# Another order for the same instructions of a two-block transformer kernel: DMA transfers in line of issue, own offsets for the first and the last batch

## The chip, the cores and the metric

The kernel runs on one core of a Trainium2 chip. The metric is the device time of one launch in microseconds (us). The core's engines each have an instruction stream of their own and work it off in order: TensorE (PE in the profile, its weight loads PEld), VectorE (DVE), ScalarE (ACT), GpSimd (POOL), and SyncE (SP), which here issues nearly all DMA transfers. An instruction waits on semaphores that other engines or landed transfers raise; everything behind it on its engine waits with it.

## The reference: what is computed

Four sequences of 256 tokens with 512 features pass through two blocks, each an attention and a feed-forward part with residuals:

```
x = x + attn_a(layernorm(x))     # 32 heads of 16, clip, layer norm on q and k, ALiBi, causal softmax
x = x + ffn(layernorm(x))        # base product, plus 8 experts of rank 16, the best 2 of them per token
x = x + attn_b(layernorm(x))     # 32 heads of 16, biases on q, k and v, causal softmax
x = x + ffn(layernorm(x))
```

All is float32 in and out.

## The kernel before

**Tiling and stages.** One sequence in one block is a stage (`g`, 0 to 7): stages 0 to 3 are the four sequences in the first block, 4 to 7 the same in the second. In the text "batch" means a stage. A stage has two tiles of 128 tokens (`t`). Its steps have names that recur below:

- `x_load` brings the tokens, `ln1_stats`, `ln1_power`, `ln1_norm` normalise, `xt` transposes on TensorE, `xt_high` and `xt_low` split the result into a high and a low part. `qkv` are the projections; each product is done as three matmuls of such parts (L656, L657, L658; in stage 0 as one, L679).
- `qkv_out`, `qk_power`, `qk_norm`, `turn` and `lift` (stages 0 to 3) finish q and k; `piece_high`, `piece_rest`, `piece_mid` and `piece_low` cut them into three bf16 pieces.
- `expand` (SP, L625) and in stage 0 `expand_k` (ACT, L858) copy the pieces by DMA into the rows of `qt` and `kt`: two halves of the heads, q and k each, six DMAs of 128 KB for each. There is one `qt` and one `kt`, so a half may be overwritten only when the stage before has done its `st` steps on it (L622).
- `s` (PE, L720 and L721) makes one head's scores, `s_max` (DVE, L1178) its row maxima; there are two banks, so `s` of a head waits for `s_max` of the head two before. `peak_pieces`, `peak_turn`, `peak_copy` and `peak_rows` bring the maxima of eight heads as rows into `qt`.
- `st` (PE, L739 and L741) makes the transposed scores of two heads less their maxima, `exp` (ACT, L955) the exponentials, `mask` (POOL, L1076) the causal zeroes, `pv` (PE, L765) the product with v, `o_copy`, `o_turn` and `o_norm` the division. `st` of a pair waits for `exp` of the pair before, as there is one pair of banks.
- `at`, `wo`, `ln2_*`, `x2t`, `h`, `route_*`, `hwt`, `ffn` and `ffn_low` are the output projection, the second layer norm, the gate, the experts and the feed-forward product; `y_store` writes the stage's result. `w_load`, `w_high` and `w_low` bring and split weights, for the second block in the middle of the run.

**What sets the order.** The order on every engine is worked out when the program is built. `work` lists some 2,500 steps with engine, length and what each waits for. `order_of_work` plays them through: whenever an engine is free, it takes among the steps that are ready (the next of each kind) the one with the lowest rank. A rank is a due time: the length of the chain from the step to the end, taken negative, plus an offset by the kind of step from the table `SHIFT`, whose second number is multiplied by the stage number. The engines' streams then hold the steps in the order found, with the semaphore waits that the data need. The times of `work` are the planner's own: on the chip an engine does not choose, it waits for the next in its stream. Steps that take a bank of the products (`ps_mm`, two banks) or the transposes' bank (`ps_tr`) wait for whoever had it before in that order.

**Transfers in the planner.** A DMA issue is a step on SP or ACT; its landing is a second step, `land_` and the name, on an imagined engine `moves` that does one transfer at a time, with lengths from `TRANSFER`. Before the change `moves` chooses by rank as the engines do, with offsets of its own in `SHIFT`.

The functions that the change touches, with the profile's line numbers:

Of the kernel before, what the change touches and what calls it, by code (L numbers as in the profile page):

```python
# [36 lines left out]
STAGES = 2 * NB  # L37
# [7 lines left out]
GH = H // NG  # L45
# [11 lines left out]
TAKEN_BY = {"wo_out": "wo", "ffn_out": "ffn", "h_out": "h", "qkv_out": "qkv", "piece_rest": "qkv"}  # L57
PRODUCTS = ("qkv", "wo", "ffn", "ffn_low", "h")
# [3 lines left out]
SHIFT = dict(at=(-249.5, 0.47), at_high=(-254.3, 0.25), at_low=(-15.4, -0.16), exp=(-163.7, -1.57),  # L62
             expand=(183.3, 0), expand_k=(-250.2, 0), ffn=(11.5, 0), ffn_low=(-29.9, 4.98), ffn_out=(127.5, 0),
             h=(19.2, -0.91), h_out=(-10.1, 0), hwt=(-204.7, 0), hwt_high=(120.5, 0.7), hwt_low=(389, 1.34),
             land_expand=(-29.1, -0.93), land_expand_k=(39.1, 0), land_w_load=(-14.3, 2.46),
             land_x2_load=(79.9, -0.27), land_x_load=(41.9, -0.79), land_y_store=(-33.8, 0), lift=(-140.3, 1.62),
             ln1_norm=(283.2, -0.03), ln1_power=(274.6, 0.81), ln1_stats=(551.2, -0.23), ln2_norm=(-107.4, -0.93),
             ln2_power=(139.3, 0.11), ln2_stats=(-99.4, 0.02), mask=(-51.8, -1.8), o_copy=(15.3, 0.28),
             o_norm=(-10.5, 0.97), o_turn=(-199.5, 0), peak_copy=(595.1, 1.39), peak_pieces=(-54.4, -1.2),
             peak_rows=(-27.6, 0), peak_turn=(-113.8, 0.06), piece_high=(-267.5, -0.3), piece_low=(-163.5, -1.99),  # L70
             piece_mid=(203.4, -1.25), piece_rest=(-184.7, -0.39), pv=(9.1, 0.17), qk_norm=(238.4, 0),
             qk_power=(21.1, 0.69), qkv=(10.6, -0.55), qkv_out=(-10.4, -3.95), route_exp=(-279.5, -2.22),
             route_max=(-22.9, 0), route_rank=(-427.8, 1.18), route_weight=(-478.6, 0), s=(0.7, 0),
             s_max=(-482.3, -1.05), small_constants=(-332.7, -0.81), st=(-18.3, 0.09), turn=(-66.3, -0.65),
# [179 lines left out]
def order_of_work(shift=SHIFT, load=LOAD):  # L254
# [33 lines left out]
    for k in steps:  # L288
        first, apart = shift.get(k[0], (0.0, 0.0))
        rank[k] += first + apart * (k[1] if len(k) > 2 else 0)  # L290
# [4 lines left out]
    while len(order) < len(steps):  # L295
        moved = True
        while moved:
            moved = False
            for engine in kinds:
# [3 lines left out]
                for kind in kinds[engine]:  # L303
# [8 lines left out]
                    if best is None or rank[k] < best[0]:  # L312
                        best = (rank[k], k)
# [1085 lines left out]
```

How the kernel before makes its waits and increments, by code:

```python
        def wait_tr_free(eng, step):  # L510
            if tr_no[step] >= 1:
                prev = tr_units[tr_no[step] - 1]
                eng.wait_ge(*reads_done[prev[0]](*prev[1:]))
# [1 line left out]
        def wait_mm_free(eng, step):  # L515
            if mm_no[step] >= 2:
                prev = mm_units[mm_no[step] - 2]
                eng.wait_ge(*reads_done[prev[0]](*prev[1:]))
# [65 lines left out]
            def w_load(n):  # L584
                if n >= N_QKV_A:
                    sp.wait_ge(*low_done(n - STAGED))
                if N_QKV_A <= n < N_QKV_A + STAGED:
                    sp.wait_ge(S["qkv_done"], qkv_no(0, NT - 1, (n - STAGED) // KC))
                sp.dma_start(pieces[n][1], pieces[n][0])\
                    .then_inc(piece_in[n] if n < N_QKV_A else stage_in[slot_of(n)], 16)
# [4 lines left out]
            def x_load(g):  # L595
                sp.wait_ge(S["xt_done"], v_tile(g - 1, 1))
                if g >= NB:
                    sp.wait_ge(S["y_stored"], 16 * NT * (g - NB + 1))
                sp.dma_start(xa[:, :, :], source(g)).then_inc(S["xa_in"], 16)
# [1 line left out]
            def x2_load(g):  # L602
                if g == STAGES - 1:
                    sp.wait_ge(S["xt_done"], v_tile(g, 1))
                elif g:
                    sp.wait_ge(S["y_stored"], 16 * NT * g)
                else:
                    sp.wait_ge(S["turned"], 4 * NT)
                sp.dma_start(sums(g)[:, :, :], source(g)).then_inc(x2_landed(g)[0], 16)
# [250 lines left out]
            def w_high(n):  # L861
                act.wait_ge(*landed(n))
                if N_LOW <= n < N_QKV_B:
```

## Time and profile before

| | us |
|---|---|
| median of 3 runs | 519.67 |
| lowest and highest | 517.86, 520.49 |
| profiled execution, its time | 518.45 |
| its span, first to last instruction | 516.5 |

| engine | busy, us | share of the span |
|---|---|---|
| TensorE matmul | 475.1 | 92% |
| VectorE | 364.1 | 71% |
| GpSimd | 270.8 | 52% |
| ScalarE | 266.1 | 52% |

Durations come from the one profiled execution. A matmul's end is modelled, and neighbouring matmuls overlap in the record, so a stretch where TensorE shows as busy is not one in which it does as much as it could.

### The profile page before, as it was taken

To read this page: it belongs to the slowest core of one execution; us is meant where nothing else is said; L and a number is where in the kernel's file an instruction comes from. 1 tells how busy PE (TensorE), PEld (TensorE's weight loads), DVE (VectorE), ACT (ScalarE), POOL (GpSimd) and SP (SyncE) were. 2 spreads that over 40 slices of the span, in tenths; PEclk is the share of its full clock that TensorE was granted. 3 is DMA by queue.
4 is the path that set the end of the run, shared out by engine and by line. 5 is a ranking of instruction groups with operands and counts; after the bars stand their busy time and mean duration, and the time that the engine had idled before them with its cause. 6 is when DMAs were issued, how large, how long until landed. Compare 5 with 4: busy or idle time off the path is not lost.

```text
span 516.5 us, 11408 instructions
## 1 busy us (share of the span) xinstructions
PE 475.1 (92%) x3784; PEld 346.9 (67%) x3784; DVE 364.1 (71%) x1553; ACT 266.1 (52%) x490; POOL 270.8 (52%) x513
## 2 busy tenths in 40 slices
PE   3999588889999999899999999999999999999876
PEld 1447354447767777678867777878687878776554
DVE  3655499276956989689948894769667874886234
ACT  5574367726763587554654565336533554255420
POOL 4596658525761585426832583556535652764230
PEclk9999798899999999999999999999999999999979
DMA  8929841440036301983055205321424041700001
GB/s 266 180 76 253 207 124 45 124 125 3 2 92 195 85 3 44 243 224 65 5 148 163 69 3 146 112 75 43 125 80 126 3 108 59 205 3 24 22 0 41
DMA packets 42850, 50.57 MB, mean 98 GB/s; under 512 B 6141, under 2 KB 31485, under 8 KB 42749
## 3 DMA queue, kind: packets, MB, share of 16 engines
q1 hardware_dynamic: 39432, 47.89, 33.6%
q10 hardware_dynamic: 3360, 1.97, 1.7%
q8 instruction: 30, 0.49, 0.4%
q14 instruction: 28, 0.22, 0.1%
HBM read 20.08 MB, written 4.19 MB: 47 GB/s over the span
## 4 chain that ended last, share of the span: by engine, by line
PE 62%; DVE 17%; POOL 6%; DMA 6%; issue 3%; ACT 3%; ACTq 1%; SPq 0%; POOLq 0%; DVEq 0%
PE ps_mm L656 11%; PE ps_mm L657 10%; PE ps_mm L658 10%; PE ps_pv L765 8%; DVE masked L1178 6%; PE ps_st L739 5%; PE ps_s L721 3%; PE ps_tr L663 3%; DMA xa<-x 2%; PE ps_s L720 2%; PE ps_st L741 2%; DMA kt<-pieces_t 2%; PE ps_pv L663 2%; DVE wq_l L1107 2%; PE ps_mm L812 1%
## 5 line engine op out<-in xcount | busy, mean ns | idle before, releaser
L1178 DVE CUSTOM_DVE_ANT_0 masked<-ps_s,cbf 128x128 f32<-128x128 f32 (+1 forms) x512 | 153.4, 352 | 23.2 <-PE ps_s L721 22.5
L955 ACT ACTIVATE pt<-ps_st 128x768 f32<-128x768 f32 x128 | 103.6, 810 | 69.3 <-PE ps_st L741 55.9
L1076 POOL TENSOR_SCALAR_AFFINE_SELECT pt<-pt 128x512 f32<-128x512 f32 x128 | 82.7, 649 | 100.7 <-ACT pt L955 100.5
L720 PE MATMUL ps_s<-kt,qt 109*128 109x128 bf16 x256 | 54.5, 226 | 11.0 <-DVE pm L1178 6.3
L721 PE MATMUL ps_s<-kt,qt 109*128 109x256 bf16 x256 | 63.7, 276 | 0.0
L765 PE MATMUL ps_pv<-pt,v 128*17 128x256 f32 (+1 forms) x1024 | 54.9, 333 | 5.2 <-DVE on L1195 3.3
L739 PE MATMUL ps_st<-qt,kt 112*128 112x256 bf16 x256 | 57.9, 280 | 1.7 <-ACT pt L955 1.4
L741 PE MATMUL ps_st<-qt,kt 112*128 112x128 bf16 x256 | 49.8, 221 | 0.0
L656 PE MATMUL ps_mm<-wq_h,xt_h 128*128 128x512 f32 x104 | 48.2, 463 | 0.0
L720 PEld LDWEIGHTS ps_s<-kt,qt 109*128 109x128 bf16 x256 | 24.7, 98 | 31.3 <-DVE pm L1178 18.4
L765 PEld LDWEIGHTS ps_pv<-pt,v 128*17 128x17 f32 x1024 | 24.1, 97 | 31.3 <-issue 13.0
L1178 DVE DVE_READ_ACCUMULATOR2_ANT pm<- 128x1 f32 x512 | 42.3, 83 | 0.0
L657 PE MATMUL ps_mm<-wq_l,xt_h 128*128 128x512 f32 x104 | 42.0, 403 | 0.0
L658 PE MATMUL ps_mm<-wq_h,xt_l 128*128 128x512 f32 x104 | 41.7, 401 | 0.0
L964 ACT ACTIVATE ot<-ps_pv 128x256 f32<-128x256 f32 x64 | 24.5, 383 | 31.9 <-PE ps_pv L765 31.3
L656 PE MATMUL ps_mm<-xt_h,wq_h 128*128 128x256 f32 x128 | 40.3, 315 | 0.0
L739 PEld LDWEIGHTS ps_st<-qt,kt 112*128 112x128 bf16 x256 | 25.0, 98 | 21.9 <-issue 14.1
L1190 DVE RECIPROCAL rc<-ps_pv 128x8 f32<-128x8 f32 x64 | 13.0, 204 | 37.0 <-PE ps_pv L663 36.9
L1051 POOL TENSOR_TENSOR pieces_t<-rest,pieces_t 128x512 bf16<-128x512 f32 x32 | 37.6, 1174 | 2.7
L657 PE MATMUL ps_mm<-xt_l,wq_h 128*128 128x256 f32 x128 | 36.0, 281 | 0.0
L658 PE MATMUL ps_mm<-xt_h,wq_l 128*128 128x256 f32 x128 | 35.9, 280 | 0.0
L1047 POOL CAST pieces_t<-rest 128x512 bf16<-128x512 f32 x32 | 20.3, 633 | 20.6 <-DVE rest L1160 18.1
(145 smaller groups left out, 1172.6 us busy)
## 6 DMA issues: line engine op xcount, KB each, us to landing
qt<-pieces_t SPq DMA_DIRECT2D x96, 128.0 KB
kt<-pieces_t SPq DMA_DIRECT2D x84, 128.0 KB
stage<-wqkv SPq DMA_DIRECT2D x18, 256.0 KB, 4.2
xa<-mid SPq DMA_DIRECT2D x5, 512.0 KB, 5.0
xa<-x SPq DMA_DIRECT2D x4, 512.0 KB, 7.4
stage<-wout SPq DMA_DIRECT2D x8, 256.0 KB, 4.4
x<-x SPq DMA_DIRECT2D x4, 512.0 KB, 4.2
mid<-x SPq DMA_DIRECT2D x8, 256.0 KB, 2.6
```

The lines of the kernel that those rows point to most:

```text
L656: pe.matmul(dst, a_h(c), b_h(c), start=start, stop=False)
L657: pe.matmul(dst, a_h(c), b_l(c), start=False, stop=False)
L658: return pe.matmul(dst, a_l(c), b_h(c), start=False, stop=stop)
L720: pe.matmul(bank[:, 0:P], qt[0:PEAK, h, 0:P], kt[0:PEAK, h, 0:P], start=True, stop=True)
L721: pe.matmul(bank[:, P:3 * P], qt[0:PEAK, h, P:2 * P], kt[0:PEAK, h, :], start=True, stop=True)\
L739: pe.matmul(bank[:, 0:3 * P].rearrange("p (b q) -> p b q", b=3)[:, 0:3:2, :], kt[0:ROWS, h, 0:P], qt[0:ROWS, h, :].rearrange("p (b q) -> p ...
L741: ins = pe.matmul(bank[:, P:2 * P], kt[0:ROWS, h, P:2 * P], qt[0:ROWS, h, P:2 * P], start=True, stop=True)
L765: ins = pe.matmul(ps_pv[32 * j:32 * j + HD + 1, cols], v[:, g % 2, part, h, :], rhs, start=part == 0, stop=part == 1, skip_group_check=Tru ...
L955: nc.scalar.activation(pt[:, p % PT_RING, :, :], ps_st[:, :].rearrange("p (e f) -> p e f", e=2)[:, :, 0:SEQ + P], ACT.Exp, scale=HD ** -0. ...
L1051: nc.gpsimd.tensor_tensor(part(pieces_t[:, u, 2, :, :], g, t), rest_of(g, u), part(pieces_t[:, u, 1, :, :], g, t), ALU.subtract)\
L1076: nc.gpsimd.affine_select(out=w, in_=w, compare_op=ALU.is_ge, fill=0.0, base=0, pattern=[[0, 4], [1, P]], channel_multiplier=-1).then_inc( ...
L1178: ins = nc.vector.tensor_tensor_reduce(masked[:, h % 2, part], bank[:, part], cbf[:, 3 * P - keys:3 * P], 1.0, -3.0e38, ALU.add, ALU.max, ...
```

## The change

No instruction is added or removed; the planner is changed, and so the order in which each engine meets its steps. Four edits do it: `moves` takes transfers in the order in which they were issued (`came`), and the `land_` offsets go; an entry of `SHIFT` may have a third number, added in stage 0, and a fourth, added in stage 7; `x_load`, `x2_load` and the once-a-stage router steps (`SINGLE`) now get the numbers that go by stage too; and the planner's length of `s_max` goes from 0.56 to 0.61. All offsets have new values.

```diff
--- before.py
+++ after.py
@@ -55,27 +55,33 @@
 
 SWITCH = 0.09
 TAKEN_BY = {"wo_out": "wo", "ffn_out": "ffn", "h_out": "h", "qkv_out": "qkv", "piece_rest": "qkv"}
+SINGLE = ("route_max", "route_exp", "route_rank", "route_weight", "hwt", "hwt_high", "hwt_low", "x_load", "x2_load")
 PRODUCTS = ("qkv", "wo", "ffn", "ffn_low", "h")
 LOAD = dict(PE=1.5, DVE=1.5)
 TRANSFER = dict(w_load=(0.8, 2.4), x_load=(1.5, 2.4), x2_load=(1.5, 2.4), y_store=(0.8, 1.8), expand=(2.6, 0.6),
                 expand_k=(2.6, 0.6))
-SHIFT = dict(at=(-249.5, 0.47), at_high=(-254.3, 0.25), at_low=(-15.4, -0.16), exp=(-163.7, -1.57),
-             expand=(183.3, 0), expand_k=(-250.2, 0), ffn=(11.5, 0), ffn_low=(-29.9, 4.98), ffn_out=(127.5, 0),
-             h=(19.2, -0.91), h_out=(-10.1, 0), hwt=(-204.7, 0), hwt_high=(120.5, 0.7), hwt_low=(389, 1.34),
-             land_expand=(-29.1, -0.93), land_expand_k=(39.1, 0), land_w_load=(-14.3, 2.46),
-             land_x2_load=(79.9, -0.27), land_x_load=(41.9, -0.79), land_y_store=(-33.8, 0), lift=(-140.3, 1.62),
-             ln1_norm=(283.2, -0.03), ln1_power=(274.6, 0.81), ln1_stats=(551.2, -0.23), ln2_norm=(-107.4, -0.93),
-             ln2_power=(139.3, 0.11), ln2_stats=(-99.4, 0.02), mask=(-51.8, -1.8), o_copy=(15.3, 0.28),
-             o_norm=(-10.5, 0.97), o_turn=(-199.5, 0), peak_copy=(595.1, 1.39), peak_pieces=(-54.4, -1.2),
-             peak_rows=(-27.6, 0), peak_turn=(-113.8, 0.06), piece_high=(-267.5, -0.3), piece_low=(-163.5, -1.99),
-             piece_mid=(203.4, -1.25), piece_rest=(-184.7, -0.39), pv=(9.1, 0.17), qk_norm=(238.4, 0),
-             qk_power=(21.1, 0.69), qkv=(10.6, -0.55), qkv_out=(-10.4, -3.95), route_exp=(-279.5, -2.22),
-             route_max=(-22.9, 0), route_rank=(-427.8, 1.18), route_weight=(-478.6, 0), s=(0.7, 0),
-             s_max=(-482.3, -1.05), small_constants=(-332.7, -0.81), st=(-18.3, 0.09), turn=(-66.3, -0.65),
-             w_high=(-349.8, -0.09), w_load=(-87.9, 0), w_low=(80.5, 0.43), w_low_pool=(57.7, 0), wo=(-20.1, 0.47),
-             wo_out=(-25.9, 0.88), x2_bias=(-117.2, 0), x2_load=(187.6, 0.05), x2_plus=(-82.6, 0), x2t=(-104, 0),
-             x2t_high=(165.7, -0.43), x2t_low=(-225.2, -2.14), x_load=(-17.8, -1), xt=(-29.9, -3.14),
-             xt_high=(-19.4, -1.1), xt_low=(-86.2, -1.24), y_store=(-89.6, -0.71))
+SHIFT = dict(at=(-258.1, 0, 38.9, -3.4), at_high=(-221.9, 0.35, 8.4, 6.5), at_low=(90, 3.4, 0.6),
+             exp=(-158.8, 2.48, -0.3, -1.4), expand=(307.5, 0.05, 17.2, -2.7), expand_k=(-130.2, -0.53, -7.4, 4.7),
+             ffn=(11.5, 0.14, 0, 11.8), ffn_low=(-12.4, 3.88, -2.1, -5.6), ffn_out=(109,),
+             h=(17.5, 0.5, -7.3, -44.8), h_out=(1.2, 0, -1.4), hwt=(-128.1, 0.78, 1.9),
+             hwt_high=(296.8, 1.17, 35.9, 20.2), hwt_low=(338.4, 0.3, 22.2, -16.5), lift=(-28.9, -1.05, -25.3, 14),
+             ln1_norm=(303.6, 0, 27.7, -5), ln1_power=(168.1, 0, -2.6, 0.7), ln1_stats=(689.2, 0, -6.6, 4.6),
+             ln2_norm=(-82.7, 0, -7.4, 9.6), ln2_power=(218.2, -2, 0, -2.5), ln2_stats=(-42, -1.34, 0.2),
+             mask=(-137.1, 0.51, -1, 1), o_copy=(-27.9, 0, 18, 5.6), o_norm=(-38, 0.41, 0, 19.7), o_turn=(-152.9,),
+             peak_copy=(603.2, -2.36, 33, 7), peak_pieces=(-62.8, 0, -5.6, 6.5),
+             peak_rows=(103.1, -1.11, -11.4, -16.1), peak_turn=(-146.8, -0.49, 4.4, 2.2),
+             piece_high=(-201.8, -1.03, 0, 46.3), piece_low=(-186.4, 0, -5.1, -23.9),
+             piece_mid=(252, 0.43, 2.7, 12.9), piece_rest=(-90.5, 1.63, 19.9, 4.3), pv=(-7.9, -1.52, 0, 0.8),
+             qk_norm=(312.3, -0.15, -12.9, -3.1), qk_power=(110.9, -2.29, 0.1), qkv=(7.7, 0.34, 1.1, -1.5),
+             qkv_out=(89.9, 0.26, 9.5, -26.9), route_exp=(-333.5, 2.8, 28.5, 12), route_max=(-4.2, -1.31, 0, -0.5),
+             route_rank=(-410.3, 0, 29, -0.8), route_weight=(-485.8, 0.81, 11.9, 3.4), s=(-18.6, 0.19, 11, -4.6),
+             s_max=(-446.8, 0.46, 0, -17), small_constants=(-301.9, -0.81), st=(-23.1, 0.96, 1.8, -0.4),
+             turn=(-109.5, -1.47, 30.8, 2.7), w_high=(-227.6, -0.09), w_load=(-157,), w_low=(236.3, 0.43),
+             w_low_pool=(-54,), wo=(-25.8, 0.15, -9.4, 14.8), wo_out=(5.5, -0.35, -0.1, -6.5),
+             x2_bias=(-138.5, 0.78, -1.7, -2.4), x2_load=(211.8, -0.67, 11.4, 5.5),
+             x2_plus=(-171.3, 0.26, 6, -10.3), x2t=(-42.3, -0.3, 32.3, -3.9), x2t_high=(129.4, 2.11, 1.2, 8.4),
+             x2t_low=(-254.7, -1.44, 9.9, 11.3), x_load=(123.2, 1.74, -8.5, -13.1), xt=(-25.4, -5.38, 6.7, -4.1),
+             xt_high=(-41.8, 0, -12.5, 2.3), xt_low=(-113.3, -0.15, -7.1, 5.5), y_store=(-146.3, -0.44, 46.6, 13.3))
 
 
 def on_vector(n):
@@ -181,7 +187,7 @@
                 add("s", (g, h), "PE", 0.18, ([] if g or h else [("small_constants", 0)]) +
                     [("s_max", g, h - 2) if p else ("s_max", b, H - 2 + h), spread(g, p // PAIRS, 0),
                      spread(g, p // PAIRS, 1)])
-                add("s_max", (g, h), "DVE", 0.56, [("s", g, h), ("peak_pieces", b, h // GH)])
+                add("s_max", (g, h), "DVE", 0.61, [("s", g, h), ("peak_pieces", b, h // GH)])
             add("st", (g, p), "PE", 0.38, [("peak_rows", g, p // 4), ("exp", g, p - 1) if p else ("exp", b, NP - 1)])
             add("exp", (g, p), "ACT", 0.83,
                 [("st", g, p), ("pv", g, (p - PT_RING) // 2) if p >= PT_RING else ("pv", b, (NP + p - PT_RING) // 2)])
@@ -286,12 +292,15 @@
         rank[k] = min([-length] + [rank[u] - handed for u in users[k]] +
                       ([rank[following[k]] - length] if k in following else []))
     for k in steps:
-        first, apart = shift.get(k[0], (0.0, 0.0))
-        rank[k] += first + apart * (k[1] if len(k) > 2 else 0)
+        first, apart, begin, end = (*shift.get(k[0], ()), 0, 0, 0, 0)[:4]
+        rank[k] += first
+        if len(k) > 2 or k[0] in SINGLE:
+            rank[k] += apart * k[1] + (begin if k[1] == 0 else end if k[1] == STAGES - 1 else 0)
     head = {kind: 0 for kind in queue}
     free = {e: 0.0 for e in kinds}
     banks, turns_free, units, given, products = 2, True, {}, set(), True
     order, events, now = [], [], 0.0
+    came = {}
     while len(order) < len(steps):
         moved = True
         while moved:
@@ -309,8 +318,9 @@
                         continue
                     if take == "products" and len(units) >= banks and len(units) - banks not in given:
                         continue
-                    if best is None or rank[k] < best[0]:
-                        best = (rank[k], k)
+                    place = came.get(k, 0.0) if engine == "moves" else rank[k]
+                    if best is None or place < best[0]:
+                        best = (place, k)
                 if best:
                     k = best[1]
                     length, take = steps[k][1], steps[k][3]
@@ -347,6 +357,7 @@
                     other = steps[u][0] != steps[k][0] or steps[k][0] in ("SP", "queue")
                     if other and (steps[u][0] == "PE") == to_tensor:
                         needs[u] -= 1
+                        came[u] = now
     return order, now
 
 
```

## Rows read from the trace of the kernel before

**Rows 1.** The page: busy time, and the span in 40 slices (tenths).
```profile
PE 475.1 (92%) x3784; PEld 346.9 (67%) x3784; DVE 364.1 (71%) x1553; ACT 266.1 (52%) x490; POOL 270.8 (52%) x513
...
PE   3999588889999999899999999999999999999876
...
DVE  3655499276956989689948894769667874886234
...
PEclk9999798899999999999999999999999999999979
```

**Rows 2.** Windows: stretch and its length, busy time by engine, granted clock, DMA.
```profile
8.00:57.00 49.00, 42.51 (x144) 24.99 (x145) 26.55 (x48) 28.77 (x55) 35.23 (x52) 0.99 0.84 197
57.00:117.00 60.00, 49.74 (x380) 29.41 (x378) 42.49 (x220) 33.28 (x65) 32.94 (x69) 0.87 0.40 112
117.00:481.00 364.00, 358.14 (x3114) 275.43 (x3112) 278.97 (x1245) 193.25 (x355) 192.95 (x371) 1.00 0.31 87
481.00:517.00 36.00, 24.70 (x152) 17.08 (x150) 13.12 (x34) 8.21 (x14) 7.11 (x12) 0.90 0.06 22
```

**Rows 3.** Windows inside the first batch's attention, same columns (PE, PEld, DVE, ACT, POOL).
```profile
57.00:63.00 6.00, 6.00 (x22) 4.05 (x20) 3.12 (x18) 1.92 (x5) 4.65 (x9) 0.54 0.73 184
63.00:85.00 22.00, 17.47 (x133) 11.03 (x131) 20.71 (x99) 14.68 (x33) 13.51 (x31) 1.00 0.35 109
85.00:94.00 9.00, 7.76 (x64) 3.80 (x62) 6.61 (x36) 5.91 (x10) 8.14 (x17) 0.62 0.01 3
94.00:113.00 19.00, 14.86 (x161) 7.71 (x157) 10.62 (x62) 10.50 (x18) 6.64 (x14) 1.00 0.51 140
113.00:117.00 4.00, 3.65 (x11) 2.81 (x10) 1.43 (x9) 0.27 (x1) 0.00 (x0) 0.59 0.48 134
```

**Rows 4.** Timeline of TensorE, 56 to 67 us: start, length, instruction, idle before it.
```profile
56.58 0.26 PE L720 MATMUL ps_s<-kt,qt 109*128 109x128 bf16 x1 [4.47 <-DMA kt<-pieces_t]
...
58.03 0.63 PE L658 MATMUL ps_mm<-wq_h,xt_l 128*128 128x512 f32 x1
...
59.74 0.33 PE L720 MATMUL ps_s<-kt,qt 109*128 109x128 bf16 x1
...
61.36 0.33 PE L720 MATMUL ps_s<-kt,qt 109*128 109x128 bf16 x1
...
62.54 0.40 PE L658 MATMUL ps_mm<-wq_h,xt_l 128*128 128x512 f32 x1
...
65.95 0.23 PE L720 MATMUL ps_s<-kt,qt 109*128 109x128 bf16 x1 [0.23 <-DVE pm L1178]
...
66.51 0.23 PE L720 MATMUL ps_s<-kt,qt 109*128 109x128 bf16 x1 [0.22 <-DVE pm L1178]
```

**Rows 5.** The chain that ended last: start, length, what, around the first scores.
```profile
46.33 10.12 DMA kt<-pieces_t
```

**Rows 6.** Timeline of ScalarE, 100 to 107 us: the first batch's last four exponentials.
```profile
101.60 0.81 ACT L955 ACTIVATE pt<-ps_st 128x768 f32<-128x768 f32 x1 [0.60 <-PE ps_st L741]
...
103.08 0.81 ACT L955 ACTIVATE pt<-ps_st 128x768 f32<-128x768 f32 x1
...
104.49 0.81 ACT L955 ACTIVATE pt<-ps_st 128x768 f32<-128x768 f32 x1 [0.59 <-PE ps_st L741]
...
106.13 0.81 ACT L955 ACTIVATE pt<-ps_st 128x768 f32<-128x768 f32 x1 [0.19 <-PE ps_st L741]
```

**Rows 7.** Waits of TensorE, 117 to 481 us: total, times, longest.
```profile
PE ps_pv L765 <- DVE on L1195: 2.6, 4, 1.4
PE ps_s L720 <- DVE pm L1178: 1.2, 4, 0.6
```

**Rows 8.** Waits of SyncE's queue over the span: total, times, longest.
```profile
SPq L622 <- PE ps_st L741: 128.6, 10, 26.8
SPq L616 <- DVE x L1283: 66.0, 10, 24.7
```

**Rows 9.** Timeline of SyncE's queue: a store and the next expansion, twice.
```profile
374.32 8.53 SPq L616 DMA_DIRECT2D out<-x  x2
384.64 0.38 SPq L610 DMA_DIRECT2D x<-mid  x1
386.92 3.79 SPq L625 DMA_DIRECT2D qt<-pieces_t  x6
...
429.44 8.20 SPq L616 DMA_DIRECT2D out<-x  x2
439.33 0.38 SPq L610 DMA_DIRECT2D x<-mid  x1
439.75 1.24 SPq L610 DMA_DIRECT2D xa<-mid  x1
442.03 3.77 SPq L625 DMA_DIRECT2D qt<-pieces_t  x6
```

**Rows 10.** Timeline of TensorE, the end: idle before the last batch's steps.
```profile
487.52 0.85 PE L765 MATMUL ps_pv<-pt,v 128*17 128x256 f32 x16 [1.10 <-POOL pt L1076]
...
492.47 0.79 PE L656 MATMUL ps_mm<-wo_h,at_h 128*128 128x512 f32 x1 [1.41 <-DVE at_l L1202]
...
501.44 0.51 PE L656 MATMUL ps_mm<-wb_h,at_h 128*128 128x512 f32 x1 [1.47 <-DVE at_l L1122]
```

## The prediction

> **What bounds the kernel now.** I read the page first, for TensorE's share and the slices where it falls; then windows over four stretches, then shorter windows inside the worst of them, and last the timelines and waits at the places they point to. The page shows a kernel held by TensorE, 475.1 of 516.5 us, with three weak places in the slice rows: the very start, slices 5 to 9, and the last three [rows 1]. The four windows put sizes on them [rows 2]. From 8 to 57 us TensorE idles 49.00 - 42.51 = 6.5 us; from 57 to 117 us, which is the attention of the first batch, 60.00 - 49.74 = 10.3 us, at a granted clock of 0.87; from 117 to 481 us only 364.00 - 358.14 = 5.9 us in all; from 481 us to the end, 11.3 us of 36. The first batch has little beside it: there is no earlier batch whose products could fill TensorE. So the order has most to win there, and little that is visible in the six stages between.
>
> **The change part by part.** No instruction is added or removed, so there is no cost of an operation to add; all that can change is who waits for whom, and at which clock TensorE works. I go by stretch and take each gain or loss against the profiled execution (518.45 us). The median of the runs is 1.2 us above that one; the sum is taken off the median.
>
> *Before the first scores (8 to 57 us).* The first `s` comes at 56.58 us after 4.47 us of idle TensorE, waiting for an expansion of k [rows 4], whose chain row is a transfer of 10.12 us [rows 5]. In that time a 512 KB load of x and weight loads share the engines. At the 197 GB/s of this stretch [rows 2] such a load takes 524 KB / 197 = 2.7 us: that much sooner or later the expansion could land if that load goes behind it or another gets in front. Bounds -2.7 to +2.7 (plus is a gain). The new rule that a transfer stands where it was issued lets the planner see this; but its offsets go the other way on SP: `expand` from 183.3 to 307.5 + 17.2, later, and `w_load` from -87.9 to -157, earlier. I take 0.
>
> The Trainium skill (DMA: Bandwidth & Descriptors, section on queues, rings and completion order) says that SP and ACT have a row of rings each and that a DMA engine alternates between the rows it has work for. By that, one line for both is wrong here, where k's first expansion comes from ACT and q's from SP; no row here separates the two. By the rule the landing that the planner now expects is off in this stretch, and the term would be anything within its bounds, which I keep.
>
> *First scores (57 to 63 us).* After the wait the granted clock is 0.54 here [rows 3]: a product's matmul is 0.63 us long where it is 0.40 us at the end of the stretch [rows 4]. Between the scores at 56.58, 59.74 and 61.36 us TensorE does products of the next batch, so VectorE, which makes the maxima, is busy only 3.12 of 6.00 us [rows 3]. From 63 us on VectorE is the limit, 20.71 of 22.00 us, and TensorE waits for it: heads follow at 65.95 and 66.51 us, 0.56 us apart [rows 3, 4]. Whatever VectorE begins sooner in the first six microseconds comes off the end of its stretch. The offset of `s` goes from 0.7 to -18.6 + 11 = -7.6 in this batch, that of the next batch's `qkv` from 10.05 to 8.04: scores move 6.3 us of due time ahead of products. The gain is at most VectorE's idle time, 6.00 - 3.12 = 2.9 us; a loss of as much is possible if the next batch's chain through those products becomes the late one. What hides the products later is TensorE's idle time from 63 to 85 us, 22.00 - 17.47 = 4.5 us. I take 2.0, near the upper end, since VectorE's row is full right after. The planner's new length of `s_max`, 0.61, stands against 0.56 us between heads in the rows: it now thinks VectorE slower than it is, by 0.05 x 32 = 1.6 us a batch, which makes it start scores early and can waste a little elsewhere. I count nothing for that alone.
>
> *Softmax of the first batch (63 to 117 us).* From 63 to 85 us VectorE has 1.3 us left: nothing. From 85 to 113 us TensorE idles (9.00 - 7.76) + (19.00 - 14.86) = 5.4 us [rows 3]. There `st`, `exp` and the next `st` wait for each other: exponentials start at 101.60, 103.08 and 104.49 us, 1.45 us apart, with 0.81 us of work in each [rows 6], and no order shortens a pair. The clock is 0.62 from 85 to 94 us and 0.59 from 113 to 117 us [rows 3], that is, at 1.2 GHz for 9.0 x 0.38 x 2 = 6.8 us and 4.0 x 0.41 x 2 = 3.3 us; at 2.4 GHz TensorE's work in them would take half, up to 3.4 + 1.6 = 5.0 us less. Products that the first scores push out of 57 to 63 us land here and make TensorE denser. Bounds 0 and 5.4 + 5.0 = 10.4; losing as much as 3 us is possible if the expansion of batch 1 slips. I take 1.5, near the low end, as the pairs' chain is most of it.
>
> *The stages between (117 to 481 us).* Idle time is 5.9 us, and the two largest waits, `pv` for `o_norm` and `s` for `s_max`, are 2.6 and 1.2 us [rows 7]. The first offsets of `s` and `pv` fall by 19.3 and 17.0 us, those of `qkv` and `wo` by 2.9 and 5.7, which should keep these chains in front. Transfers fill 0.31 of the engines' time here [rows 2], so their line seldom matters. Bounds -6 (1 us for each of six stages) and +5.9; I take 1.0, near the waits that are named.
>
> *The end (481 us on).* After the last `pv` each step waits for the one before: 1.10, 1.41 and 1.47 us are such waits [rows 10], and nothing is left to fill them. The offset of `h` in stage 7 falls by 44.8 and that of `ffn` rises by 11.8, which can hand the gate its turn sooner. Bounds -1 and +1.5; I take 0.5.
>
> Sum: 0 + 2.0 + 1.5 + 1.0 + 0.5 = 5.0 us, so 513.5 on the profiled execution and 519.7 - 5.0 = 514.7 on the median. All upper ends together are 2.7 + 2.9 + 10.4 + 5.9 + 1.5 = 23.4 us, all lower ends 2.7 + 2.9 + 3 + 6 + 1 = 15.6 us.
>
> **The rivals.**
>
> *Nothing that can be told.* The binding chains keep their order: the `st` and `exp` pairs, VectorE's run of maxima and the serial end have no choice in them, and the line of transfers is idle two thirds of the time between. The first six microseconds may give 1 to 2 us that the next expansion's wait takes back: the expansion may be issued only when `st` is through, and SP spends 128.6 us on just that wait [rows 8]. Time 519, between 517.1 and 522.3. Against it: so many offsets change that identical timing would be chance.
>
> *Slower: a store in front of an expansion.* SP is one stream. `y_store` goes from -89.6 to -146.3 and `expand` from 183.3 to 307.5, so where the planner sees both ready, stores and loads now go first by 181 us more of due time. SP already stands 66.0 us at stores whose result isn't there [rows 8], 8.53 and 8.20 us in two of them; behind these the expansion is issued 386.92 - (384.64 + 0.38) = 1.9 us and 442.03 - (439.75 + 1.24) = 1.0 us after SP is free [rows 9]. That is all the cover: a store that on the chip comes later than that holds q and k of the next stage, `s` begins late, and the idle time between, 5.9 us now, grows. At 1.2 us beyond cover in each of six stages it costs 7.2 us: 526.9. With 2.6 / 6 = 0.45 us a stage it begins to be slower than can be told from no change. Against it: TensorE's waits between show no transfer among the large ones now [rows 7].
>
> *A large gain.* The middle is less full than it looks: with VectorE busy 278.97 and weight loads 275.43 of 364 us [rows 2], no engine is truly full there, and a better interleaving could also take time out of stretches that the record shows as busy. With half of the upper ends, 11.7 us, the time is 508.0.
>
> For this one the Trainium skill speaks (Trainium Kernel Development and Optimization, section Performance Expectations): busy matmul time is a bad measure of nearness to the limit since matmuls are pipelined, and the busy share of weight loads a better one. Here that share is 76% against 98% for matmuls between 117 and 481 us [rows 2]; by the rule the room there is, as an estimate, up to 364 - 275 = 89 us and not 5.9.
>
> **How the numbers follow.** A difference of 0.5%, 2.6 us, is about what a measurement of this kernel tells from none. The forecast (510 to 517.1 us) has 0.42, the large gain 0.13, nothing 0.22, slower 0.23. So faster 0.55, same 0.22, slower 0.23. The range is 505 to 525: it takes in half of the large gain and half of the slower case and leaves out some 0.18. The forecast's own range is 510 to 517.
>
> **What would show it.** Right: the first `s` still near 56.6 us; between 57 and 63 us VectorE busy over 4.5 us of 6; the first batch's last `exp`, now at 106.13 us [rows 6], 2 to 4 us earlier; a granted clock over 0.87 from 57 to 117 us; idle TensorE from 117 to 481 us at 5 us or less; the tail as long as now. Wrong: first scores interleaved with products as before; a wait of `s` for a transfer of `pieces_t` in the stages between, with SP at a store just before it (the slower case); or a gain that lies mainly between 117 and 481 us, in stretches that are busy now.

## The result, and the profile after

The changed kernel takes **513.17 us** (median of 4 runs, 509.97 to 514.81) against 519.16 us for the kernel before on the same chip (4 runs, 517.86 to 520.49). The ratio is 0.988, with a 95% interval of 0.9848 to 0.9911: 4.6 to 7.9 us faster. Forecast were 514.7 us. The profiled execution took 512.57 us, its span 510.6 us, so the two profiled executions differ by 5.9 us and can be held against each other part by part.

The page of the changed kernel, first the busy times and then the slices in tenths, answers to [rows 1]:

```profile
PE 468.6 (92%) x3784; PEld 343.7 (67%) x3784; DVE 363.3 (71%) x1553; ACT 267.8 (52%) x490; POOL 273.7 (54%) x513
...
PE   2989597789999999999999999999999999999876
...
PEclk9999979999999999999999999999999999999989
```

The instructions are the same in number; TensorE is busy 6.5 us less, and of four slices with a granted clock under nine tenths two are left. The windows that answer to [rows 2], and under them those that answer to [rows 3] (length, then PE, PEld, DVE, ACT, POOL busy, granted clock, DMA share, GB/s):

```profile
8.00:57.00 49.00, 43.08 (x151) 25.61 (x152) 26.39 (x52) 28.20 (x54) 35.79 (x49) 1.00 0.80 194
57.00:117.00 60.00, 47.22 (x397) 28.85 (x397) 42.86 (x228) 37.21 (x73) 34.69 (x77) 0.94 0.42 114
117.00:481.00 364.00, 358.57 (x3142) 274.90 (x3140) 279.62 (x1238) 195.49 (x354) 195.21 (x369) 1.00 0.30 88
481.00:517.00 36.00, 19.70 (x100) 14.36 (x98) 11.45 (x30) 4.40 (x8) 5.28 (x9) 0.93 0.04 15
...
57.00:63.00 6.00, 3.29 (x20) 1.44 (x19) 5.41 (x35) 1.96 (x5) 4.31 (x12) 1.00 1.03 233
63.00:85.00 22.00, 18.64 (x128) 12.55 (x128) 17.22 (x84) 16.92 (x37) 15.31 (x31) 0.84 0.28 86
85.00:94.00 9.00, 5.80 (x66) 3.03 (x64) 6.04 (x31) 5.79 (x11) 7.96 (x19) 1.00 0.36 107
94.00:113.00 19.00, 15.49 (x164) 8.59 (x165) 12.77 (x77) 10.21 (x18) 6.91 (x17) 1.00 0.45 122
113.00:117.00 4.00, 4.00 (x22) 3.24 (x21) 1.41 (x3) 2.34 (x6) 0.19 (x1) 1.00 0.23 65
```

Fixed windows mislead once the work has moved in time: the fourth of them holds 5 us less of TensorE's work than before, since the third now reaches further into the program. So I cut both traces at the same events instead: the first `s`, the end of each batch's last exponential, and the end of the span. The marks are these exponentials (0.81 us long), of the first and the last batch after and of the last batch before; the one that ends the first batch before is in [rows 6].

```profile
103.40 0.81 ACT L966 ACTIVATE pt<-ps_st 128x768 f32<-128x768 f32 x1 [0.60 <-PE ps_st L752]
...
480.08 0.81 ACT L966 ACTIVATE pt<-ps_st 128x768 f32<-128x768 f32 x1
```

```profile
485.95 0.81 ACT L955 ACTIVATE pt<-ps_st 128x768 f32<-128x768 f32 x1
```

| part, us | before | after | gain |
|---|---|---|---|
| start to the first `s` | 56.58 | 55.78 | 0.8 |
| first batch, to 106.94 and 104.22 | 50.36 | 48.44 | 1.9 |
| batches 1 to 7, to 486.76 and 480.90 | 379.82 | 376.68 | 3.1 |
| the end, to 516.50 and 510.62 | 29.74 | 29.73 | 0.0 |

**The first scores.** TensorE's timeline, answering to [rows 4]:

```profile
55.78 0.22 PE L731 MATMUL ps_s<-kt,qt 109*128 109x128 bf16 x1 [2.63 <-DMA kt<-pieces_t]
...
57.51 0.23 PE L731 MATMUL ps_s<-kt,qt 109*128 109x128 bf16 x1
...
58.15 0.40 PE L669 MATMUL ps_mm<-wq_h,xt_l 128*128 128x512 f32 x1
58.39 0.23 PE L731 MATMUL ps_s<-kt,qt 109*128 109x128 bf16 x1
...
63.84 0.92 PE L674 MATMUL ps_tr<-ident_r,xa 128*128 128x128 f32 x4 [1.95 <-ACT xa L886]
```

Products still stand between the scores, as before; one product step (three matmuls) has moved ahead of the first `s`, so that three steps stand between it and the fifth score where four did. But TensorE waits 2.63 us for k's expansion and not 4.47, and behind that wait the granted clock is 1.00 and not 0.54 (a product's matmul takes 0.40 us from the first one on). VectorE is busy 5.41 of the six microseconds where it was 3.12. From 63 to 85 us this lead is given back: TensorE waits 1.95 us for a normalised tile of x, the clock is 0.84, and VectorE is busy 17.22 us against 20.71. From 57 to 85 us it has been through 35 + 84 = 119 instructions, before 18 + 99 = 117. What is kept comes after 85 us, where the clock was 0.62 and 0.59 in two windows of [rows 3] and is now 1.00.

**The stages between.** Windows from the end of the first batch to the end of the last, before and then after:

```profile
106.94:486.76 379.82, 371.60 (x3216) 283.17 (x3216) 288.02 (x1297) 198.31 (x365) 196.22 (x378) 1.00 0.31 88
```

```profile
104.22:480.90 376.68, 369.28 (x3218) 281.59 (x3215) 288.37 (x1287) 200.23 (x365) 198.07 (x378) 1.00 0.31 89
```

TensorE's idle time falls only from 379.82 - 371.60 = 8.2 to 7.4 us. The other 2.3 of 3.1 us come out of time in which TensorE shows as busy. The record of its weight loads shows some of that: their waits in the same two stretches, before and after (total, times, longest):

```profile
PEld ps_pv L765 <- issue: 11.3, 41, 1.6
PEld ps_s L720 <- DVE pm L1178: 9.2, 29, 0.8
```

```profile
PEld ps_pv L776 <- issue: 8.7, 40, 0.4
PEld ps_s L731 <- DVE pm L1189: 7.3, 25, 0.4
```

These two fall by 2.6 and 1.9 us; other weight loads wait longer now, as those of `s` by "issue", so that in all the time without a weight load falls only from 379.82 - 283.17 = 96.7 to 95.1 us. In the waits of TensorE itself the two large ones of [rows 7] fall to 0.4 us each, from 117 to 481 us:

```profile
PE ps_s L731 <- DVE pm L1189: 0.4, 2, 0.2
PE ps_pv L776 <- DVE on L1206: 0.4, 1, 0.4
```

Batch by batch nothing is uniform. Batches 2 and 3 before and then after (a batch runs from one last exponential to the next):

```profile
160.74:222.24 61.50, 59.30 (x481) 43.16 (x480) 52.16 (x208) 38.62 (x74) 32.84 (x66) 1.00 0.41 113
222.24:276.79 54.55, 52.77 (x482) 41.35 (x481) 44.18 (x207) 28.35 (x52) 27.41 (x54) 1.00 0.41 110
```

```profile
157.89:222.16 64.27, 62.71 (x510) 45.85 (x510) 56.17 (x214) 41.54 (x78) 34.85 (x66) 1.00 0.43 125
222.16:268.43 46.27, 45.27 (x431) 35.00 (x429) 37.16 (x187) 24.96 (x44) 25.50 (x52) 1.00 0.29 83
```

Batch 2 takes 2.8 us longer with 29 more matmul records in it, batch 3 takes 8.3 us less with 51 fewer. Batches 4 to 7 together, from 276.80 to 486.76 us before and from 268.43 to 480.90 us after, take 2.5 us longer. Work has moved from one batch beside another, and only the sum tells.

**SP and the end.** SP's waits and its timeline, answering to [rows 8] and [rows 9]:

```profile
SPq L633 <- PE ps_st L752: 112.1, 12, 20.8
SPq L627 <- DVE x L1294: 62.1, 11, 27.1
```

```profile
369.68 7.87 SPq L627 DMA_DIRECT2D out<-x  x2
379.24 0.38 SPq L621 DMA_DIRECT2D x<-mid  x1
383.34 4.00 SPq L636 DMA_DIRECT2D qt<-pieces_t  x6
...
429.12 4.48 SPq L636 DMA_DIRECT2D qt<-pieces_t  x6
433.64 2.48 SPq L627 DMA_DIRECT2D out<-x  x2
```

In one of the two stages the expansion now goes ahead of the store, in the other it stands 383.34 - 379.62 = 3.7 us behind a load (1.9 us before). No wait of TensorE for a transfer of `pieces_t` shows between 117 and 481 us. Two of the three waits of [rows 10] are as before, and the first of them, 1.10 us of `pv` for its mask, is gone without the end being shorter. TensorE's timeline has

```profile
486.20 0.50 PE L667 MATMUL ps_mm<-wo_h,at_h 128*128 128x512 f32 x1 [1.41 <-DVE at_l L1213]
...
493.92 0.42 PE L823 MATMUL ps_s<-wg,at_h 128*128 128x272 f32 x1 [1.47 <-DVE at_l L1133]
```

### The profile page after: what moved, and what is told of

The parts are those of the page before. It is cut to its first block, busy times and chain, and to the rows that moved or that the text cites. A ratio compares the mean times of both kernels' runs of the same rounds, so it can differ in the third digit from the quotient of the medians.

```text
span 510.6 us, 11408 instructions
## 1 busy us (share of the span) xinstructions
PE 468.6 (92%) x3784; PEld 343.7 (67%) x3784; DVE 363.3 (71%) x1553; ACT 267.8 (52%) x490; POOL 273.7 (54%) x513
## 4 chain that ended last, share of the span: by engine, by line
PE 62%; POOL 10%; DVE 10%; DMA 7%; issue 5%; ACT 4%; SPq 2%; ACTq 0%; POOLq 0%; DVEq 0%
PE ps_mm L667 11%; PE ps_mm L668 10%; PE ps_mm L669 10%; PE ps_pv L776 8%; PE ps_st L750 5%; PE ps_s L732 4%; PE ps_tr L674 3%; DVE masked L1189 3%; DMA xa<-x 3%; PE ps_s L731 3%; PE ps_pv L674 2%; DMA stage<-wgate 2%; PE ps_st L752 2%; SPq L636 2%; POOL pt L1087 2%
## 5 line engine op out<-in xcount | busy, mean ns | idle before, releaser
L1087 POOL TENSOR_SCALAR_AFFINE_SELECT pt<-pt 128x512 f32<-128x512 f32 x128 | 84.2, 660 | 100.4 <-ACT pt L966 100.4
L667 PE MATMUL ps_mm<-wq_h,xt_h 128*128 128x512 f32 x104 | 46.9, 451 | 1.0 <-issue 1.0
```

Of the source, the lines that this page charges most:

```text
L667: pe.matmul(dst, a_h(c), b_h(c), start=start, stop=False)
L1087: nc.gpsimd.affine_select(out=w, in_=w, compare_op=ALU.is_ge, fill=0.0, base=0, pattern=[[0, 4], [1, P]], channel_multiplier=-1).then_inc( ...
```

## The experiments

All are told by the same parts. "Ratio" is to the kernel before on the same chip, with its 95% interval; the parts are those of each kernel's profiled execution.

| kernel | median, us | ratio | first `s` | first batch | batches 1 to 7 | end |
|---|---|---|---|---|---|---|
| before (profiled) | 519.16 | 1 | 56.58 | 50.36 | 379.82 | 29.74 |
| after (profiled) | 513.17 | 0.988 [0.9848, 0.9911] | 55.78 | 48.44 | 376.68 | 29.73 |
| a2_after | 513.12 | 0.9885 [0.9852, 0.9918] | 60.58 | 49.12 | 377.06 | 29.71 |
| h1_new_then_old | 527.22 | 1.0176 [1.013, 1.0221] | 56.18 | 49.94 | 389.66 | 29.85 |
| h2_old_then_new | 530.04 | 1.023 [1.0189, 1.0271] | 55.69 | 49.80 | 391.44 | 31.83 |
| p2_offsets_only | 512.63 | 0.9895 [0.9856, 0.9935] | 56.21 | 47.77 | 376.68 | 29.69 |
| p4_no_begin | 512.66 | 0.9887 [0.9851, 0.9922] | 53.77 | 47.98 | 377.10 | 29.12 |
| p5_no_end | 521.05 | 1.0038 [1.0003, 1.0074] | 55.94 | 50.56 | 380.10 | 33.71 |
| w4_new_w_low | 527.87 | 1.0162 [1.0133, 1.0191] | 54.98 | 48.80 | 389.99 | 30.59 |
| p3_smax_056 | 538.34 | 1.0399 [1.0349, 1.045] | 56.52 | 57.73 | 390.97 | 30.62 |
| d1_old_filled | 517.51 | 0.9972 [0.9939, 1.0004] | 56.48 | 49.05 | 378.60 | 28.03 |
| e1_old_one_moved | 518.19 | 0.9979 [0.9958, 1.0001] | 61.24 | 50.10 | 380.21 | 31.56 |
| d2_new_filled | 510.86 | 0.9854 [0.9816, 0.9891] | 54.97 | 52.51 | 377.85 | 28.14 |
| d3_new_end_filled | 512.69 | 0.9892 [0.9844, 0.994] | 55.28 | 49.00 | 377.57 | 28.13 |

### Can the order be taken in pieces?

The planner runs under one set of rules until the first batch's last `exp` is placed, and under the other from there on.

```diff
+LATE = ("exp", 0, 15)
...
-                    place = came.get(k, 0.0) if engine == "moves" else rank[k]
+                    place = came.get(k, 0.0) if engine == "moves" and new else by[new][k]
...
+                    if k == LATE:
+                        new = not new
```

> The changed planner until the first batch's last exponential is placed, the old one (old offsets, transfers by rank, 0.56 for s_max) from there. Theory A, each stretch keeps its own gain: the first batch's last exponential ends 2.7 us before the old 106.94 and that stays to the end, 516.5 us (515.5 to 517.5). Rival B, the order is one piece and a seam loses what it gained: 519 us or more, the 2.7 us gone by the third batch.

> The reverse: the old planner until the first batch's last exponential, the changed one from there. Theory A, each stretch keeps its own gain: the 3.2 us that the changed kernel wins after the first batch stay, 516.0 us (515 to 517). Rival B, one piece: 519 us or more, and the stages after the second lose what they won.

Both lose: 527.22 and 530.04 us, slower than either kernel. The first batch of h1, in the changed order, is 49.94 us; batches 1 to 7 take 389.66, 13 us more than after, and batch 2 alone 72.01 (64.27 after). So with this seam the gain of one part can't be had by changing that part, and the experiment can't apportion it. The reason that I suppose, which no run shows: a due time is measured against those of other kinds, and where half of a batch's chain is placed under one scale and the rest under another, the rest comes late.

### The rule or the offsets?

The offsets stay as changed, the line of issue goes (transfers are again placed by due time, with the six `land_` offsets of before):

```diff
+SHIFT = dict(land_expand=(-29.1, -0.93), land_expand_k=(39.1, 0), land_w_load=(-14.3, 2.46), ...
-                    place = came.get(k, 0.0) if engine == "moves" else rank[k]
+                    place = rank[k]
```

> The changed kernel with the transfers of the planner by rank again, with the old offsets for the landings. The streams of SP stay the same, TensorE's differs in 76 places. Theory A, the line of transfers is a small part: within 2.6 us of the changed kernel's 513.2, 511 to 516. Rival C, the line of issue carries the gain: 517 us or more.

512.63 us, and every part within 0.7 us of after. The line of issue, as a rule, contributes nothing that can be measured; the offsets, with the planner's length of `s_max`, do all. The other way round there was nothing to run: with the offsets of before the rule gives the order of before on every engine. Nor does the third edit do anything: with `SINGLE` left empty the changed planner gives the same stream on every engine. The offsets of before with the new length of 0.61 give a third order (it differs from the order of before in 818 of TensorE's 968 places); it was not run, so what the length is worth by itself stays open. The Trainium skill (DMA: Bandwidth & Descriptors, on queues, rings and completion order) says that a DMA engine takes turns between the rows it has work for, and that SP and ACT have a row each; by that, one line for both is a wrong picture. No run here shows how the chip does it; p2 shows that the planner's picture of it didn't matter.

### Which offsets? The first batch's, the last batch's, one weight step, one length

```diff
# p4_no_begin
-... (begin if k[1] == 0 else end if k[1] == STAGES - 1 else 0)
+... (end if k[1] == STAGES - 1 else 0)
# p5_no_end
+... (begin if k[1] == 0 else 0)
# w4_new_w_low
-             ... w_low=(236.3, 0.43),
+             ... w_low=(80.5, 0.43),
# p3_smax_056
-                add("s_max", (g, h), "DVE", 0.61, ...
+                add("s_max", (g, h), "DVE", 0.56, ...
```

> The changed kernel without the first batch's own offsets (third number taken as 0). TensorE's stream differs in 81 places, the first a pv of the first batch; the order of the first scores is the same. Theory A, these offsets are a small part: within 1.5 us of the changed kernel's 513.1, the first batch's part from first score to last exponential within 1 us of 48.8. Rival F, they carry what the first batch won: that part back at 50 us, time 515 us or more.

The first batch's own offsets are worth nothing that can be told: 512.66 us against 513.12 to 513.17. They change 81 places of TensorE's order, from the first batch's first `pv` on; the first scores stand in the same order without them.

> The changed kernel without the last batch's own offsets (fourth number taken as 0). The streams are the same until the seventh batch. Theory L, they set how much is left to fill the last batch: from the seventh batch's last exponential to the eighth's, 51.0 us in the changed kernel, 3 us or more longer, 516 us or more. Rival: the end is serial anyway, within 1.5 us of 513.1.

The last batch's offsets are worth about 8 us: without them 521.05 us. The streams are the same until batch 6 (the first batch of this execution is 2.1 us longer than in the changed kernel's all the same). Windows of p5 over batch 7 and the end, then the same two of the changed kernel:

```profile
432.12:486.60 54.48, 52.09 (x436) 37.25 (x434) 35.34 (x170) 23.80 (x42) 26.50 (x48) 1.00 0.21 65
486.60:520.30 33.70, 21.15 (x96) 15.27 (x96) 11.06 (x29) 4.41 (x9) 5.32 (x9) 0.85 0.04 16
```

```profile
429.90:480.90 51.00, 49.43 (x427) 37.42 (x426) 34.44 (x165) 22.70 (x39) 24.72 (x46) 1.00 0.24 75
480.90:510.60 29.70, 19.80 (x101) 14.46 (x99) 11.45 (x30) 4.40 (x8) 5.32 (x9) 0.94 0.05 18
```

Batch 7 is 3.5 us longer and the end 4.0. TensorE's timeline of p5 at the seam:

```profile
485.54 0.22 PE L752 MATMUL ps_st<-qt,kt 112*128 112x128 bf16 x1
...
487.36 0.84 PE L776 MATMUL ps_pv<-pt,v 128*17 128x256 f32 x16 [1.10 <-POOL pt L1087]
```

the largest wait of TensorE in its end:

```profile
PE ps_tr L674 <- DVE hs L1284: 3.5, 1, 3.5
```

and the same seam of the changed kernel:

```profile
479.82 0.22 PE L752 MATMUL ps_st<-qt,kt 112*128 112x128 bf16 x1
479.85 0.47 PE L667 MATMUL ps_mm<-wo_h,at_h 128*128 128x512 f32 x1
...
481.32 0.39 PE L669 MATMUL ps_mm<-wo_h,at_l 128*128 128x512 f32 x1
...
481.73 0.84 PE L776 MATMUL ps_pv<-pt,v 128*17 128x256 f32 x16
```

The changed kernel has two products of `wo` left to put between the last `st` and the `pv` that waits for its mask, and so no wait there; p5 has none left and waits 1.10 us. Then p5 waits 3.5 us for the routed hidden values (`hs`), 0.7 us after. Beside this serial chain, what is kept back was worth more than what is done early.

> The changed kernel with one offset set back: w_low, VectorE's split of weights, 80.5 for 236.3. The streams are the same until the third batch. Theory W, the splits of the second block's weights are what the third and fourth batch gain by: the fourth batch's last exponential, 268.4 us in the changed kernel, is 5 us or more later, and the time is 519 us or more. Rival: another step carries it, the time stays at 516 us or less.

One offset of the low weight pieces set back costs 527.87 us. The theory that went with it had the time (519 us or more), but it had the loss in by the fourth batch (batch 3), and there it fell: at the end of that batch the kernel is 1.2 us behind the changed one (269.64 against 268.43), and the 13.3 us of batches 1 to 7 are lost in batch 2 (+2.3), batch 4 (+3.4), batch 5 (+2.1) and above all batch 7 (57.68 against 51.00).

> The changed kernel with the planner's length of s_max set back to 0.56, all else as changed; the streams differ from the first batch on, TensorE's in 816 places. Theory B, the order is one piece and its offsets hold for this length alone: 520 us or more, lost between the second and the last batch, not in the first. Rival: 0.56 is nearer to the 0.56 us between heads in the trace and costs nothing: 515 us or less.

The time, 538.34 us, is as the theory that it is one piece with the offsets had it, but the place was not: the first batch loses as well (57.73 us, where I had expected nothing), at a low clock:

```profile
56.52:114.25 57.73, 45.68 (x331) 27.13 (x331) 35.79 (x182) 34.51 (x64) 31.84 (x68) 0.73 0.34 94
```

So 0.05 us in one length, with 816 places of TensorE's order changed by it, outweighs the whole gain four times over. Of the 64 kinds whose offsets the change alters, on the other hand, 41 can be set back one at a time, and all five that SP issues together (`expand`, `x_load`, `x2_load`, `y_store`, `w_load`), without any engine's stream changing at all.

### The first batch: order or clock?

d1 is the kernel before with 17 throwaway products in the wait ahead of the first `s`; e1 is the kernel before with the one product step moved that the changed order does ahead of the first scores.

```diff
# d1_old_filled
+                if step == ("s", 0, 0):
+                    fill(ps_s, wq_h[:, 0, 0, :], 17)
# e1_old_one_moved
+    plan.remove(("qkv", 1, 1, 2, 0))
+    plan.insert(plan.index(("s", 0, 0)), ("qkv", 1, 1, 2, 0))
```

> The kernel before with 17 idle products of 128x512 (about 4.0 us, result thrown away) ahead of the first scores, in the 4.47 us in which TensorE waits for the expansion; the order is the old one. Theory D, what the first scores lost was the clock after that wait: granted clock near 1.0 from 57 to 63 us, products 0.40 us there, VectorE busy over 4 of 6 us, the first batch ends 1 to 2 us sooner, 517.2 to 518.2 us. Rival E, the order of scores and products is what counts: VectorE stays near 3.1 of 6 us and the time at 519.2 within 0.8.

> The kernel before with one product step of batch 1 (the first quarter of a v projection, three matmuls) done before the first scores instead of after the second. Theory D: the wait for the expansion falls from 4.47 to 3.4 to 3.8 us, the clock stays at 2.4 GHz from 57 to 63 us, and the time falls by 0.5 to 1.5 us, to 517.5 to 518.5 us beside a kernel before of 519. Rival: the wait is still long enough to lose the clock, granted clock below 0.7 from 57 to 63 us, and the time stays within 0.3 us of before.

In d1 the stretch looks as the theory of the clock has it:

```profile
57.00:63.00 6.00, 4.42 (x26) 2.71 (x26) 5.93 (x31) 0.81 (x1) 2.82 (x7) 1.00 0.88 206
```

With the order of before and a granted clock of 1.00, VectorE is busy 5.93 of 6 us and the first batch takes 49.05 us, within the scatter of the changed order. In time this is worth 0.28% [-0.04, 0.61], not to be told from nothing. e1, with a median of 518.19 us and a ratio of 0.9979 [0.9958, 1.0001], settles nothing: its profiled execution is the longest of its 12 (525.34 us), with 61.24 us to the first `s`, a wait of 4.1 us and the low clock behind it again.

The other executions say more. The same six microseconds, counted from the first `s`, in a2 (the changed order, a wait of 4.39 us for k's expansion), p4 (the changed order at this place, 2.03 us) and h2 (the order of before, 2.19 us):

```profile
60.58:66.58 6.00, 4.83 (x23) 3.18 (x23) 4.62 (x27) 2.72 (x4) 4.46 (x13) 0.77 1.14 232
```

```profile
53.77:59.77 6.00, 5.01 (x21) 3.16 (x21) 4.48 (x23) 2.98 (x4) 4.30 (x12) 0.72 1.13 251
```

```profile
55.69:61.69 6.00, 4.37 (x26) 2.74 (x26) 5.34 (x30) 1.26 (x3) 5.29 (x11) 1.00 0.82 197
```

So the high clock of the changed kernel's profiled execution isn't the order's alone: a2, p4, p5 and h1 have the changed order there and a clock of 0.72 to 0.77, and h2 has the order of before and 1.00 without a filler. Sorted by this clock, the first batch takes on average 48.5 us in the changed order, or nearly that, at 0.93 to 1.00 (after, p2, w4, d3), 49.4 at 0.72 to 0.77 (a2, h1, p4, p5), 49.4 in the order of before at 1.00 (h2, d1) and 50.2 at 0.51 and 0.53 (before, e1). Order and clock each go with some 0.9 us of the first batch; as single executions lie up to 1.4 us off these averages, neither share is clear of the scatter.

### The rerun, and a version that beats both

a2 is the changed kernel again. d2 fills the wait at the first scores (10 products), one in the first batch (7) and five at the end; d3 fills only the end's.

```diff
+LAST = {("o_turn", 7, 7): 1, ("at", 7, 1): 2, ("wo", 7, 0, 2): 5, ("x2t", 7, 0): 4, ("h", 7, 0): 5}
...
+                if step in LAST:
+                    fill(ps_st, wb_h[:, 0, :], LAST[step])
```

> The changed kernel once more, unchanged, so that its gain and its profile are had twice. Theory A: the ratio to the kernel before is again 0.985 to 0.992, the first batch's last exponential ends within 1 us of 104.2, TensorE's time at the half clock is again 10 to 14 us. Rival N: the profile's parts scatter by more than 1.5 us from run to run, so that 2.7 us in the first batch is not a gain of that stretch.

> The changed kernel with idle products (results thrown away) in waits of TensorE: 10 ahead of the first scores, 7 ahead of the transpose of batch 2's first tile, 17 in five waits of the last batch's end. Theory D, the half clock costs time: 10.2 us at half clock in the changed kernel nearly go, the time falls by 1.5 to 3 us, to a ratio 0.003 to 0.006 below that of the changed kernel in the same call. Rival: TensorE isn't what binds there, within 0.002 of the changed kernel; the clock is up and the milestones stay.

> The changed kernel with idle products (results thrown away) in five waits of the last batch's end alone, 17 of them, none before. Theory D, the half clock at the end costs time: from the last exponential to the end 28.0 to 28.4 us where the changed kernel has 29.7, and 511.4 to 512.4 us. Rival: the gain of the kernel with more idle products came from the first batch; 29.7 us again and 513.1.

a2 repeats the ratio, 0.9885; its first batch ends at 109.70 us, not within 1 us of 104.2, and the last section says where that time lies. d2 has the lowest median, 510.86 us, but its interval overlaps that of the changed kernel, so the gain over it is not shown. In its profiled execution, the longest of its six (515.40 us), the first batch is the longest of this order, 52.51 us, at a clock of 0.84; whether by its fillers or by chance stays open. In both the end behaves as wanted. The end of d3:

```profile
481.85:510.00 28.15, 22.38 (x118) 15.96 (x116) 11.44 (x30) 4.41 (x9) 5.33 (x9) 1.00 0.05 19
```

28.1 us at a clock of 1.00, against 29.7 at 0.94. The changed order's end without fillers takes 29.73, 29.71, 29.69 and 29.12 us (after, a2, p2, p4). In the run times of d3 (512.69) nothing of these 1.6 us can be told. In the order of before the end scatters by itself: 28.03 us at 1.00 in d1, which has no filler there, 29.74 at 0.88 in before and 31.56 at 0.84 in e1.

## Why the prediction was right, and where it was not

**The time and the direction** came out: 514.7 forecast, 513.17 measured, inside both ranges. The terms came out unevenly, and that their sum came so near is in part luck.

**Start, 0 forecast.** 0.8 in the two traces, within the bounds of 2.7. The runs with an undisturbed start have the first `s` at 55.69 to 56.58 us in the order of before (three) and at 53.77 to 56.21 us in the changed one (eight: after, p2, p4, p5, w4, h1, d2, d3). The medians differ by 56.48 - 55.53 = 1.0 us and the ranges overlap, so whether this is the order's stays open. So does the wait of TensorE for k ahead of it: 4.47, 4.1 and 2.2 us in before, e1 and h2, and 1.6 to 4.4 us in the changed order. The argument from SP's offsets (`expand` later, `w_load` earlier) was void: set back together they change nothing.

**First scores, 2.0, and softmax of the first batch, 1.5.** Together 1.9 in the two traces and 1.1 over the runs that share an order up to there or nearly (before, e1 and h2 average 50.1; after, a2, p2, p4, p5, w4, d3 and h1 49.0), whose single values overlap (49.8 to 50.4 against 47.8 to 50.6). So 3.5 was too much. The step that failed is the reason given for the 2.0: "scores move 6.3 us of due time ahead of products". In these six microseconds they didn't; products stand between them as before, and one step that stood behind the second score now stands ahead of the first. That was the sign that I had named as one against me, and p4, without the 11 that `s` has in this batch, begins its scores in the same order. The row I had asked for (over 4.5 of 6 us) came for another reason: the clock behind the wait was 1.00 in this execution. That the clock alone does it is shown by d1 and h2, in the order of before; and p4, with a wait of 2.03 us and a clock of 0.72, has 4.48 of 6 us in the changed one. And the 2.0 were given back between 63 and 85 us. The second term had the right place: the two low-clock windows in it are gone, and the last exponential starts 106.13 - 103.40 = 2.7 us earlier (0.8 of it the start's), at a clock of 0.94 over the 60 us, as the signs asked.

**The stages between, 1.0.** This is the mis-sized term: it measured 3.1, and 2.4 to 3.1 if the runs with fillers count on both sides (378.6 to 380.2 us in before, d1 and e1 against 376.7 to 377.9 in after, a2, p2, p4, d2 and d3: no overlap, so this gain is clear of the scatter). The error is in what I sized it by, idle time of TensorE, of which 0.8 us went; 5.4 us are left from 117 to 481 us, where the sign said 5 or less. The rest came from stretches in which TensorE shows as busy, which the prediction had only in its rival of the large gain and named as what would prove it wrong. The Trainium skill (Trainium Kernel Development and Optimization, Performance Expectations) warns of just that measure. By its own, the weight loads' busy share, the stretch stands at 283.17 / 379.82 = 75% before and 281.59 / 376.68 = 75% after: the room that it shows is still there, and the gain took about a thirtieth of it (3.1 of 379.82 - 283.17 = 97 us).

**The end, 0.5.** 0.0. But the reason, that the last batch's offsets (`h`, `ffn`) hand the gate its turn sooner, touched the costliest part of the change: p5 loses about 8 us without them. They don't shorten the end against before, as far as one pair of traces tells (the end of before scatters from 28.0 to 31.6 us); they keep the new order from lengthening it and the last batch, which I had not considered.

**The rivals.** "Nothing" is excluded by the interval. The slower one had a false premise: I read 181 us of due time as an order on SP, and no stream depends on it; one of the two expansions even passed its store. (The 0.45 us a stage in its last step is a slip: 2.6 / 6 is 0.43.) A large gain didn't come. By the two traces the terms were off by +0.8, -1.6 (the first batch's two together), +2.1 and -0.5 us, so the sum, 5.0 against 5.9, owes something to their making up for each other.

**What stays open:** what makes the stretches between denser, step by step. The hybrids and the single setbacks show that it hangs on the offsets together, and no run took it apart further.

## What to carry to other kernels

An order made by a planner from due times can hang on many numbers at once: look at it batch by batch from event to event, and don't expect to get half of its gain by taking half of its numbers, or to read from one offset what it will do. Here 41 of 64 do nothing alone, a whole column of them (the first batch's) costs nothing that can be told when it goes, and the one that was run by itself, `w_low`, costs more than the whole gain. Size a reordering not by TensorE's idle time only: 2.3 of the 3.1 us came out of time that its record shows as busy, and the weight loads' record showed some of that. Keep some independent products for the serial end. Where a stretch behind a wait is slow, look at the granted clock, in more than one execution, before crediting the order.

## What was not expected of the hardware

**Much of the scatter of the run times lies ahead of the first scores.** The changed kernel's second profiled execution was 5.85 us longer, and 4.8 of these lie before its first `s`. From 20 to 26 us its transfers moved 113 GB/s with the DMA engines busy 0.98, where the first execution moved 177 with 0.84. e1, the other late one (first `s` at 61.24 us), moved 103 with 0.95 there, and before 195 with 0.84; why some executions are slow there stays open. That of a2, then of after:

```profile
20.00:26.00 6.00, 6.00 (x18) 2.86 (x17) 4.07 (x9) 4.39 (x8) 3.86 (x6) 1.00 0.98 113
```

```profile
20.00:26.00 6.00, 6.00 (x21) 3.06 (x20) 4.17 (x9) 3.58 (x7) 3.98 (x7) 1.00 0.84 177
```

From the end of the first batch on the two agree within 0.4 us over 377 us, and single batches mostly within 0.1. Before, d1 and e1, with one order there, spread by 1.6 us. So a table by parts shows an effect of some 2 us between the first batch and the end in two profiles, where 12 timed runs leave an interval of 2 to 4 us.

**The clock behind a wait.** After 2.63 us of idle TensorE the granted clock was 1.00, after 4.47 us it was 0.54, and with 17 throwaway products in that wait 1.00. The length of the wait doesn't settle it: after 2.03 us (p4) it was 0.72 and after 2.19 us (h2) 1.00, and what does stays open. Filling the end's waits brought its clock from 0.94 to 1.00 and the part from 29.7 to 28.1 us; d1, in the order of before, had both without a filler there.
